# A table load moved by 60 steps, output pairs moved by one step, FFN matmuls dealt anew, and small matmuls placed earlier

## What was changed

Four things. The small activation with Tanh, which has its table loaded, goes from step 11 to step 71. Output pairs that stood behind steps with u % 16 = 12 stand behind those with 13. The weights by which FFN matmuls are dealt to even and odd steps go from 9 and 16 to 7 and 10; the numbers per step of a group of 16 were 6,9,5,9,5 / 9,4,9,4,8 / 5,7,4,7,4,7 and become 6,9,5,9,5 / 8,6,7,6,7 / 5,7,4,7,5,6. In the run-in's loop the two first queries, the keys and the gates come one or two tiles earlier, and so does the end of the first four FFN units.

```diff
--- before.py
+++ after.py
@@ -49,7 +49,7 @@
     ffn_at = [[] for _ in range(STEPS)]
     for g in range(STEPS // 16):
         for i, (s0, n) in enumerate(((0, 5), (5, 5), (10, 6))):
-            weight = [(9, 16)[(s0 + k) % 2] for k in range(n)]
+            weight = [(7, 10)[(s0 + k) % 2] for k in range(n)]
             lo = 0
             for k in range(n):
                 hi = -(-NKI * sum(weight[:k + 1]) // sum(weight))
@@ -75,7 +75,7 @@
         extra_at[64 * (ph + 1) + 6].append(("d", ph, 0))
 
 
-    f_step = [u for u in range(136, 192) if u % 16 in (7, 12)][:7] + [u for u in ends if u > 204 and u % 16 in (1, 7, 9, 15)]
+    f_step = [u for u in range(136, 192) if u % 16 in (7, 13)][:7] + [u for u in ends if u > 204 and u % 16 in (1, 7, 9, 15)]
     f_step = f_step[:12] + [249, STEPS - 1]
     for n in range(14):
         extra_at[f_step[n]].append(("f", n, 0))
@@ -263,8 +263,8 @@
 
 
         small_at = [[] for _ in range(KT)]
-        for i, e in ((0, ("t", 0)), (2, ("c", 1)), (3, ("c", 2)), (4, ("c", 3)), (6, ("q", 0)), (8, ("q", 1)), (9, ("k", 0)),
-                     (10, ("g", 0)), (11, ("g", 1)), (12, ("g", 2)), (13, ("g", 3))):
+        for i, e in ((0, ("t", 0)), (2, ("c", 1)), (3, ("c", 2)), (4, ("c", 3)), (5, ("q", 0)), (6, ("q", 1)), (7, ("k", 0)),
+                     (8, ("g", 0)), (9, ("g", 1)), (10, ("g", 2)), (11, ("g", 3))):
             small_at[i].append(e)
         small = [e for at in small_at for e in at]
 
@@ -746,9 +746,9 @@
                     mm.then_inc(p_raw[c], 1)
                 for e in small_at[o]:
                     small_mms(t, e)
-                if o in (14, 16):
+                if o in (12, 16):
                     t.wait_ge(v_hg, 4)
-                    for un, k in ((0, 7), (1, 4), (2, 0), (3, 1)) if o == 14 else ((4, 2), (6, 3)):
+                    for un, k in ((0, 7), (1, 4), (2, 0), (3, 1)) if o == 12 else ((4, 2), (6, 3)):
                         ffn_mm(t, un, KT, k)
                         ffn_mm(t, un, KT + 1, k).then_inc(p_ffn, 1)
                 if o >= 5 and o % 2 == 1:
@@ -877,6 +877,7 @@
                 elif u == B_STEP + 5:
                     s.wait_ge(a_ln, 2)
                     s.activation(var_f[:, 0:CH], var_f[:, 0:CH], AF.Exp, scale=-0.5).then_inc(a_rstd, 1)
+                elif u == 64 + 7:
 
                     s.activation(warm[:, :], bqkh[:, 0:1], AF.Tanh)
                 if u + 1 in f_step:
```

## The computation

```python
xn = _layernorm(x, axis=-1)                       # x: 4 x 2048 x 4096
s = attn(xn)        # C_q = xn@Wq_d+bq_d (12), C_kv = xn@Wkv_d+bkv_d (4)
                    # q = C_q@W_qk+b_qk; softmax(q.C_kv / 2); V = C_kv@Wv_u+bv_u; out@Wo+bo
g = _silu(ffn(xn))  # base = xn@base_W.T; logits = xn@gate_W.T; softmax of the top 2 of 28;
                    # h = (xn@lora_A) * gate * 2; base + h@lora_B
x = x + s * g
```

## Baseline

| what | value |
| --- | --- |
| median time | 849.09 us (847.67 to 861.78, 3 runs) |
| the profiled execution: time, span | 851.18 us, 849.6 us |
| TensorE matmul busy | 795.0 us (94%) |
| ScalarE busy | 606.9 us (71%) |
| VectorE busy | 271.8 us (32%) |
| spans of the cores 0 to 7 | 843.0, 846.3, 839.2, 849.6, 845.6, 847.8, 841.2, 844.9 us |
| mean granted clock of the cores 0 to 7 | 0.994, 0.993, 0.996, 0.986, 0.990, 0.987, 0.994, 0.993 |

### Its profile

How to read it: one execution, slowest core, us unless ns; L and a number is a source line. 1 busy time by engine, 2 the same in 40 slices (tenths; PEclk the granted TensorE clock), 3 DMA queues, 4 the chain that set the end, 5 groups by cost and what they waited for, 6 DMA issues and landing times.

```text
span 849.6 us, 15532 instructions; the slowest of 8 cores (839.2 to 849.6 us)
## 1 busy us (share of the span) xinstructions
PE 795.0 (94%) x5586; PEld 293.2 (35%) x5586; DVE 271.8 (32%) x389; ACT 606.9 (71%) x631; POOL 81.7 (10%) x157
## 2 busy tenths in 40 slices
PE   2989989899999999999999999999999999999995
PEld 1333433332333333333333333333333333333442
DVE  1000349951442221211100242222323141224896
ACT  2444366468788879888898788888888888883331
POOL 4236113100000000000000000000000000000000
PEclk9999989997999999999999999999999999999999
DMA  8999999980867676877777968998431446546698
GB/s 119 164 159 161 164 164 165 158 138 1 150 112 138 120 127 119 151 142 134 138 132 140 188 123 172 188 155 195 95 95 35 103 114 192 128 102 176 135 302 314
DMA packets 40205, 123.30 MB, mean 145 GB/s; under 512 B 4256, under 2 KB 5664, under 8 KB 32448
## 3 DMA queue, kind: packets, MB, share of 16 engines
q0 software_dynamic: 21840, 88.55, 61.8%
q1 hardware_dynamic: 18288, 33.71, 12.1%
HBM read 194.01 MB, written 16.78 MB: 248 GB/s over the span
## 4 chain that ended last, share of the span: by engine, by line
PE 74%; DMA 11%; ACT 5%; issue 5%; DVE 4%; POOL 1%; ACTq 0%; DVEq 0%; SPq 0%; POOLq 0%
PE arena L400 49%; PE arena L573 10%; PE arena L581 8%; DMA xb<-xT_own 7%; ACT pbuf L895 4%; DMA outT<-xr 3%; PE arena L520 2%; PE arena L493 2%; DVE xb L921 2%; PE arena L602 1%; DMA xr<-xT_own 1%; PE arena L701 1%; DVE fb L926 1%; PE arena L501 0%; PE arena L703 0%
## 5 line engine op out<-in xcount | busy, mean ns | idle before, releaser
L895 ACT ACTIVATE pbuf<-arena 128x1024 bf16<-128x1024 f32 x512 | 490.7, 1025 | 99.3 <-PE arena L573 91.7
L400 PE MATMUL arena<-xb,bwr 128*128 128x512 bf16 x1920 | 474.9, 383 | 7.3 <-DVE fb L926 4.2
L400 PEld LDWEIGHTS arena<-xb,bwr 128*128 128x128 bf16 x1920 | 168.4, 98 | 260.4 <-issue 96.3
L926 DVE TENSOR_TENSOR fb<-arena,rstd 128x512 f16<-128x512 f32 x50 | 34.5, 690 | 270.4 <-PE arena L400 270.4
L573 PE MATMUL arena<-q,ckv 6*128 6x512 bf16 x1024 | 111.0, 387 | 4.8 <-ACT pbuf L895 4.3
L581 PE MATMUL arena<-pbuf,kaug 128*32 128x512 bf16 x1024 | 79.3, 386 | 0.0
L573 PEld LDWEIGHTS arena<-q,ckv 6*128 6x128 bf16 x1024 | 29.7, 91 | 120.0 <-issue 118.7
L804 ACT ACTIVATE xsq<-xb 128x1024 bf16<-128x1024 bf16 x32 | 33.8, 1057 | 38.8 <-DMA xb<-xT_own 37.8
L335 POOL DMA_DIRECT2D bwr<-bwl x28 | 14.8, 529 | 427.1 <-PE arena L400 427.1
L832 ACT ACTIVATE xsq<-xst 128x1024 bf16<-128x1024 bf16 x32 | 32.6, 1051 | 26.0 <-DMA xst<-xT_oth 16.4
L1023 DVE SCALAR_TENSOR_TENSOR tbuf<-arena,boh,tbuf 128x512 f32<-128x512 f32 x62 | 43.6, 744 | 17.3 <-PE arena L520 17.1
(11 more groups left out here) (159 smaller groups left out, 429.0 us busy)
## 6 DMA issues: line engine op xcount, KB each, us to landing
wor<-wol POOLq DMA_DIRECT2D x32, 1024.0 KB, 12.7
bwr<-bwl POOLq DMA_DIRECT2D x28, 1088.0 KB, 9.6
xr<-xT_own SPq DMA_DIRECT2D x32, 512.0 KB, 6.5
outT<-xr SPq DMA_DIRECT2D x31, 512.0 KB, 6.9
xb<-xT_own POOLq DMA_DIRECT2D x32, 256.0 KB, 18.0
xst<-xT_oth POOLq DMA_DIRECT2D x32, 256.0 KB, 23.9
xst<-la POOLq DMA_DIRECT2D x4, 504.0 KB, 20.3
bwr<-bwl POOLq DMA_DIRECT2D x6, 256.0 KB, 17.6
```

The lines of the kernel that those rows point to most:

```text
L400: return t.matmul(bank(k), w, x, start=(ki == 0), stop=(ki == NKI - 1), skip_group_check=True)
L895: s.activation(pslot(u, half), bank(p, 2), AF.Exp).then_inc(a_exp, 1)
L926: v.tensor_tensor(fslot(mo, c), bank(k), rstd[:, tok(c)], ALU.mult).then_inc(v_f, 1)
```

## On the chip

About level: a run takes 0.42% less time than it did.

The kernel takes 845.7 us (median of 20 runs, from 840.3 us) against 849.1 us: ratio 0.9958, 95% interval 0.9942 to 0.9974. Measured a second time beside the kernel before, it took 843.8 us against 849.9 us: 0.9929, interval 0.9909 to 0.9949. The first gain is 3.4 us, the second 6.1 us; both are clear of zero and far under 2%. Medians are of all runs, while ratios and intervals leave out the few slow runs, in which one half of the cores had a lower clock.

What follows compares the result with a forecast made beforehand. TensorE was taken to set the pace from step 0 on, with ScalarE counting only where TensorE waits for it. The sum was 849.1 - 4 - 1 - 0.5, or about 844 us; predicted 844.0 us, between 838.0 and 850.0.

Steps and rivals of the forecast that it cites:

- the table load at step 11: ScalarE at step 11: moving Tanh ends TensorE's 1.40 us stop and the clock loss behind it; about 4 us gained.
- that the load goes to step 71: ScalarE at step 71: its 1.82 us of idle time takes the moved load, 1.28 + 0.20 us, without a stop.
- the new deal of FFN matmuls: FFN matmuls dealt to the steps: their number stays the same, so given nothing, within 1 us either way.
- The output pairs: Output pairs moved from step 12 to 13: their bank is free later in ScalarE's order; perhaps 1 of 2.1 us goes.
- The run-in: Before the steps: keys reach VectorE about 1 us sooner, first query still waits for latents; at most 1 us, 0.5 summed.
- the strongest way to slower: First query in the run-in: longer stop drops the clock on more cores, 3 to 5 us each; then 852 us.

## Afterwards

### Why the prediction was right, and which of its terms were not

The forecast was 844 us from 849.1 us, nearly all of it from Tanh's table load; measured were 845.7 us, and 843.8 us the second time. The total is right, and so is the largest cause. That the total came so close is in part luck: one term put at nothing gives 3 us on undisturbed cores, and a wait that the forecast didn't look at probably takes some of it back.

**The main cause: the table load at step 11.** With it alone taken away the kernel took 850.6 us against 855.0 us (ratio 0.9955, 0.9937 to 0.9973); the whole change had 0.9958 and 0.9929. On a core whose clock held, steps 0 to 63 fell from 155.34 to 153.55 us; on cores whose clock fell behind TensorE's stop they had taken up to 159.75 us, and none of eight did so without the load. The prediction gave it 4 us, 1.4 us for the stop and the rest for the clock on the slowest cores. The stop proved 1.8 us in the length of the stage. The fall of the clock, read from the granted clock as a loss of 5.2 us, lengthened the stage by 1.3 to 4.4 us on the four cores struck.

**A step that failed: that the load goes to step 71.** The forecast looked for 1.82 us of idle ScalarE there to take 1.28 + 0.20 us. No load stands there: the kernel loads a table at step 60 anyway, behind a branch, before and after, and that set holds Tanh. There were four loads and now there are three, so the early one bought nothing. It could have been read from the trace before: a load of 1.28 us stands behind the branch there too, though Tanh's had come 49 steps earlier. The Trainium skill, "ScalarE activation tables: per-element evaluation and per-set limits", section "Table sets in the compiler and the runtime", says that the loads are placed per block; the load of 1283 ns that stands at the branch in every one of these traces agrees.

**The term that was mis-sized: the new deal of FFN matmuls, taken as nothing.** The argument was that the number of matmuls stays and ScalarE has slack. With the deal alone, steps 0 to 63 fell by 1.96 us and steps 192 to 255 by 1.07 us, 3 us in all. Average slack was the wrong measure. In steps 0 to 63 a query or another piece took one of the three pairs of PSUM banks, the even step behind it had but four FFN matmuls (0.97 us from their start to the scores), and the scores came too early for their banks: 0.64 and 0.89 us for a group that takes 0.40. With six matmuls they took 0.40 and 0.46. No list of waits shows this, since these waits lie inside a group of matmuls. In steps 192 to 255 scores waited for exponentials behind an output pair's Tanh, 0.87 us a group and 0.66 with the deal. Steps 64 to 127, which have neither queries nor output pairs, didn't change with it (142.03 and 142.02 us).

**The output pairs** were given 1 us of the 2.1 us of waits seen. With them at odd steps, and the new deal in place, steps 128 to 191 were 1.57 us shorter and those waits were gone; with the deal alone this stage hadn't changed.

**The run-in** was given 0.5 us, at most 1. The runs can't tell that from nothing: alone it had a ratio of 0.9996 (0.9982 to 1.001), and the change without this part took 844.1 us and with it 843.8 us. VectorE got its keys sooner as forecast. But TensorE waits for the latents, which no earlier place for the query brings sooner, with work behind it instead of ahead of it: on one chip 3.0 us of wait on the mean of the cores with this part against 0.6 us without. All eight cores there showed a granted clock of 0.74 to 0.91 from 110 to 130 us, against one of eight without it. So the strongest way to slower that the forecast named, the clock falling there on more cores, came true on that chip; on another chip the old run-in showed a lower clock on two to four cores of eight, and the new one on five. The price that the forecast gave it, 3 to 5 us, did not come: step 0 started 0.6 us later with the new run-in on the one chip and about 1 us sooner on the other.

**What the sum leaves.** On cores without a disturbance the steps are 6.26 us shorter, and on the mean of the cores the clock behind the load adds 1.6 us (the excess over 155.34 us of the four cores struck, 12.96 us, over eight). That is 7.9 us. In the two profiles of the first measurement the mean of the cores fell by 8.1 us, from 844.7 to 836.6 us; over all runs of the second it fell by 6.2 us. The likely taker of the difference is a residual load that lands late, at one output pair of steps 128 to 191: there VectorE and then TensorE wait. In the second measurement's profile of the changed kernel that stage exceeds 151.54 us by 1.8 us on the mean of its cores and by 6.9 us on one; in the first measurement's profiles it does so by 0.5 us with the change and 0.1 us before. TensorE waited for this load on 8 of 32 cores with the pairs at even steps and on 19 of 32 with odd ones, where it comes to this place 1.3 us sooner in the stage. So the faster steps give part of their gain back when the load is late. The metric is the slowest of eight cores, and shows whichever of them is struck. Open stays whether the load itself also lands later, and why the same change gave 3.4 us in one measurement and 6.1 us in the other, whose intervals overlap little.

### What to carry to other kernels

A stop of 1.40 us on the engine that sets the pace was followed by a fall of the clock that cost up to 4.4 us more, and on some cores only: look at the granted clock of every core behind a stop, not at the stop's length alone. Take a table load out where the compiler puts another one behind a later branch anyway. Measure a pipelined loop by the length of its stages between two fixed instructions; here it resolved 0.05 us where the time of the whole kernel moves by several us, and it found waits hidden inside groups, of which the list of waits says nothing. When the engine that sets the pace gets faster, look for the transfers that it now meets too early: here a stage in which a load came late was up to 6.9 us longer on one core.

### What the runs showed of the hardware

The same stop of 1.40 us was followed by a fall of the clock on four cores of the kernel before and by none on the other four. Core 5 of the kernel before, behind the stop (L573 are scores, L400 FFN matmuls, L581 the values, L468 a query), and then its windows, in which the last three numbers are the granted clock, the DMA share and GB/s:

```profile
199.75 0.39 PE L573 MATMUL arena<-q,ckv 6*128 6x512 bf16 x2 [1.40 <-ACT pbuf L895]
200.07 2.27 PE L400 MATMUL arena<-xb,bwr 128*128 128x512 bf16 x7
202.28 0.61 PE L573 MATMUL arena<-q,ckv 6*128 6x512 bf16 x4
202.82 1.04 PE L581 MATMUL arena<-pbuf,kaug 128*32 128x512 bf16 x8
203.80 1.03 PE L468 MATMUL arena<-ckv,wqkz_b 32*128 32x512 bf16 x2
204.76 1.89 PE L400 MATMUL arena<-xb,bwr 128*128 128x512 bf16 x4
```
```profile
199.75:201.00 1.25, 1.25 (x7) 0.55 (x8) 0.00 (x0) 1.25 (x2) 0.00 (x0) 1.00 0.00 0
201.00:202.00 1.00, 1.00 (x4) 0.20 (x2) 0.00 (x0) 1.00 (x2) 0.00 (x0) 0.51 0.00 0
```

Four FFN matmuls take 1.89 us there and 1.04 us at the full clock: the granted clock is at the lower of its two levels, 1.2 GHz for 2.4 GHz, and the fall sets in some 1.3 us behind the end of the stop, when TensorE is busy again. The Trainium skill, "TensorE: Matmul & The Clock Gate", section "Part 1: The HAM clock gate", also has these two levels alone; the two spacings agree.

On core 3 the table load of 1.28 us at step 11 was followed by its activation at once: it began at 200.08 us, and the activation at 201.37 us.
